# Sign rows on ScalarE for a quarter of a histogram, longer scan chunks, and earlier loads, in a two-layer graph network on one Trainium2 core

### Which function is being tuned?

```python
N, E = 12500, 400000          # nodes, edges; the edges come sorted by dst
# layer 0: sum, maximum and mean of the 32 edge attributes over the edges of each source node
seg_sum = segment_sum(edge_attr, src, N)
seg_max = segment_max(edge_attr, src, N)
cnt     = segment_sum(ones, src, N)                    # the source histogram
h = concat([seg_sum, where(cnt > 0, seg_max, 0), seg_sum / max(cnt, 1), u[0]])
x = layernorm(x + relu(h @ W1 + b1) @ W2 + b2)
# layer 1: two graph convolutions over src -> dst with self loops
deg = 1 + segment_sum(ones, dst, N);  dis = 1 / sqrt(deg)
y = relu(dis * (segment_sum((x * dis)[src], dst, N) + x * dis) @ V1 + c1)
z = dis * (segment_sum((y @ V2 * dis)[src], dst, N) + y @ V2 * dis) + c2
x = layernorm(x + z)
```

### Which lines change?

The low one-hot rows stay as they are. Of the 24 tiles of a group, 18 keep their one-hot high rows; for the other 6 ACT writes sign(key - edge) for 99 half-integer edges, PE multiplies these into a second PSUM bank, and half the differences of its neighbouring columns are added to the counts. ACT also counts a block's edges (sign of the masked row, with a sum). The masks run 8 groups behind the histogram, and its first two groups are written ahead of a wait of DVE. The scan takes 17 chunks (100, 15 times 191, 160) instead of 25 times 125. In the node stage `outputs` comes ahead of the next `turn_features` on PE and waits for the first operation on the former PSUM result rather than for the end of its chain. The first two blocks' histograms of each convolution are loaded earlier.

```diff
-SJ = 125
-SCHUNKS = COLS // SJ
+SJ = 191
+SFIRST, SLAST = 100, 160
+SSIZES = [SFIRST] + [SJ] * 15 + [SLAST]
+SCHUNKS = len(SSIZES)
+LEAD = SUPER - BLOCKS                  # 131 - 123
+BY_SIGN = 6
...
+        ps_above = bank(1, W + 1)
-        agg = area(0, W, D)
+        agg = area(12544 + 9408, W, D)
...
 SP, counts_in(q, b, h):
-                if not at_start(b):
-                    sp.wait_ge(r_built, b + (q * BLOCKS - 1))
+                early = 2 * (b == 0) if at_start(b) else 0
+                if q or not at_start(b):
+                    sp.wait_ge(r_built, b + (q * BLOCKS - 1 + early // 2))
...
-                blocks_with_nodes(sp, lambda b, h: counts_in(q, b, h), nodes_in)
+                blocks_with_nodes(sp, lambda b, h: None if at_start(b) else counts_in(q, b, h), nodes_in)
+                if not q:
+                    for b in range(2):
+                        counts_in(1, b, b)
...
+            for b in range(2):
+                counts_in(0, b, b)
             for q in range(2):
-                sp.wait_ge(m_done, (q + 1) * STEPS)
                 layer(q)
 ACT:
-            paired(act, BLOCKS, keys_out)
+            def signs(s, e):
+                if not at_start(s):
+                    act.wait_ge(a_used, s - 1)
+                for q in range(BY_SIGN):
+                    op = nc.scalar.activation(above[e][:, q, 0:W + 1], edges_at, ACT.Sign, scale=-1.0,
+                                              bias=key_f[:, s, q:q + 1] ...)
+                op.then_inc(a_sign, 1)
+            def edges_counted(b, h):
+                act.wait_ge(p_masked, b + 1)
+                nc.scalar.activation(present[h], masked[h][:, :], ACT.Sign,
+                                     accum_out=edges_of[:, bass.ds(b, 1)]).then_inc(p_counted, 1)
...
+            for s in range(LEAD + 1):
+                signs(s, s % 2)
+            def signs_and_keys(b, h, i):
+                if not (isinstance(b, int) and b + LEAD + 1 >= SUPER):
+                    signs(b + (LEAD + 1), (h + LEAD + 1) % 2)
+                edges_counted(b, h)
+                keys_out(b, h, i)
+            paired(act, BLOCKS, signs_and_keys)
 PE, count(s, e):
+                pe.wait_ge(a_sign, s + 1)
                 for k in range(min(COLS - s * ST, ST) if isinstance(s, int) else ST):
-                    mm = nc.tensor.matmul(ps_src, all_lo[e][:, k // 2, :, k % 2], all_hi[e][:, k // 2, :, k % 2], ...)
+                    if k < ST - BY_SIGN:
+                        mm = nc.tensor.matmul(ps_src, all_lo[e][:, k // 2, :, k % 2], all_hi[e][:, k // 2, :, k % 2], ...)
+                    else:
+                        mm = nc.tensor.matmul(ps_above, all_lo[e][:, k // 2, :, k % 2],
+                                              above[e][:, k - (ST - BY_SIGN), 0:W + 1], ...)
...
             def count_and_turn(b, k, i):
-                count(b, k % 2)
+                count(b + LEAD, (k + LEAD) % 2)
                 turn_keys(b, k)
 PE, node stage:
-                        pe.wait_ge(m_done, g)
+                        pe.wait_ge(m_chain, g * 13 - 12)
...
                 def body(g, h, i):
+                    outputs(g)
                     turn_features(g + 1, 1 - h)
-                    outputs(g)
                     hidden(g + 1)
 DVE, count(s, e): the high rows
-                hots((all_lo[e], all_hi[e]), 2 * PAIRS, ...)
+                for k, o, columns, m, n in ((0, all_lo[e], col2, P, ST // 2), (1, all_hi[e], col2_hi, W, (ST - BY_SIGN) // 2)):
+                    op = V.tensor_tensor(o[:, 0:n], ..., ALU.is_equal)
...
 DVE, mask_block(b, k):
-                V.tensor_scalar(present[:, :], got_dst[k], at, None, ALU.is_equal, ALU.add,
-                                accum_out=edges_of[:, bass.ds(b, 1)]).then_inc(p_counted, 1)
...
-            V.tensor_copy(cnt[:, :], ps_src).then_inc(n_cnt, 1)
+            link(V.tensor_copy(cuts, ps_above))
+            link(V.tensor_tensor(total[:, :], cuts[:, 0:W], cuts[:, 1:W + 1], ALU.subtract))
+            V.scalar_tensor_tensor(cnt[:, :], total[:, :], 0.5, ps_src, ALU.mult, ALU.add).then_inc(n_cnt, 1)
 DVE, scan(g, h): the same operations over n = SSIZES[g] columns; all chunks written out in place of a loop
-            paired(dve, SCHUNKS, scan)
+            for g in range(SCHUNKS):
+                scan(g, g % 2)
```

More of the change, by code:

```diff
@@ L43 @@
 KP = SUPER * ST
-SJ = 125
-SCHUNKS = COLS // SJ
+SJ = 191
+SFIRST, SLAST = 100, 160
+SSIZES = [SFIRST] + [SJ] * 15 + [SLAST]
+SSTARTS = [sum(SSIZES[:g]) for g in range(len(SSIZES))]
+SCHUNKS = len(SSIZES)
 SW = 7
@@ L68 @@
 EPS = 1e-5
+assert sum(SSIZES) == COLS
 assert E % P == 0 and SUPER % 2 and SCHUNKS % 2 and STEPS * SW == W and RT % 2 == 0
@@ L184, in areas @@
             return [area(at + k * step, *shape, dt=dt) for k in range(n)]
-        SCAN = 2 * SJ * D
         col_i = area(35300, P * 2, dt=I32)
@@ L199, in build @@
         masked = areas(23424, 2, 64, P, dt=BF16)
-        present = area(23552, P)
+        present = areas(23552, 2, P, P)
+        above = areas(41900, 2, BY_SIGN * 50, BY_SIGN, 100, dt=BF16)
+        key_f = area(42600, SUPER, BY_SIGN)
+        cuts = area(43470, W + 1)
+        edges_at = area(43580, W + 1)
         numbers = areas(43700, 4, P // 2, P, dt=BF16)
@@ L227, in build @@
         at += 2 * W
-        assert at <= BIGW
-        scan_out = areas(0, 2, SJ * D, SJ, D)
+        assert at <= 41900
         INLEN = (SJ + 1) * ROW
-        scan_in = areas(SCAN, 2, INLEN, INLEN)
-        agg = area(0, W, D)
+        scan_in = areas(0, 2, INLEN, INLEN)
+        scan_out = areas(2 * INLEN, 2, SJ * D, SJ, D)
+        flag, sign, limit = areas(2 * INLEN + 2 * SJ * D, 3, SJ, SJ)
+        assert 2 * INLEN + 2 * SJ * D + 3 * SJ <= BIGW - W * D
         half = [areas(HZ * P // 2 * 2 * h, 2, HZ * P // 2, HZ, P, dt=BF16) for h in range(2)]
         ys = [area(12544 + 9408 * k, W, YW, dt=BF16) for k in range(2)]
+        agg = area(12544 + 9408, W, D)
         at = 12544 + 2 * 9408
@@ L263, in build @@
         high = pair("high", [P, W], F16)
-        flag = sb("flag", [P, SJ])
-        sign = sb("sign", [P, SJ])
-        limit = sb("limit", [P, SJ])
         whole_c = sb("whole_c", [P, SCHUNKS])
@@ L334, in build @@
             "s_low", "s_turned", "s_keys", "s_xready", "s_xpad", "s_xb"))
-        a_onehot, a_used = (sem(n) for n in ("a_onehot", "a_used"))
+        a_onehot, a_used, a_sign, a_key = (sem(n) for n in ("a_onehot", "a_used", "a_sign", "a_key"))
         n_cnt, n_sums, n_chain, n_seed, n_deg, n_root = (sem(n) for n in (
@@ L462, in _, with scan_load @@
                 :, COLS - 1, A:A + 1]).then_inc(c_next, 16)
-            def scan_load(g, h, i):
-                if not at_start(g):
+            def scan_load(g, h):
+                at, n = SSTARTS[g], SSIZES[g]
+                if g >= 2:
                     sp.wait_ge(c_scan, g - 1)
                 sp.dma_start(scan_in[h][:, 0:ROW],
[L468 to L472, removed]
+                             edge_view(by_src)[:, at * ROW:(at + 1) * ROW]).then_inc(c_in[h], 16)
+                sp.dma_start(scan_in[h][:, ROW:(n + 1) * ROW],
+                             edge_view(by_src, 1)[:, at * ROW:(at + n) * ROW]).then_inc(c_in[h], 16)
+            for g in range(SCHUNKS):
+                scan_load(g, g % 2)
             def node_load(mode):
@@ L495, in counts_in @@
             def counts_in(q, b, h):
-                if not at_start(b):
-                    sp.wait_ge(r_built, b + (q * BLOCKS - 1))
+                early = 2 * (b == 0) if at_start(b) else 0
+                if q or not at_start(b):
+                    sp.wait_ge(r_built, b + (q * BLOCKS - 1 + early // 2))
                 sp.dma_start(dst_row[h], dst_rows[bass.ds(b, 1), :].to_broadcast([P, P])).then_inc(r_row[h], 16)
                 for z in range(2):
-                    if not at_start(b):
-                        sp.wait_ge(r_half, b * 2 + (2 * q * BLOCKS - 3 + z))
+                    if q or not at_start(b):
+                        sp.wait_ge(r_half, b * 2 + (2 * q * BLOCKS - 3 + early + z))
                     sp.dma_start(half[h][z].rearrange("p k i -> p (k i)"),
@@ L548, in _ @@
                 if b >= 4:
-                    pool.wait_ge(p_counted, b - 3)
+                    pool.wait_ge(p_masked, b - 3)
                     pool.sem_inc(p_seen, 1)
@@ L622, in keys_out @@
                     "p a k e -> p (a k) e"), ps_keys[h].rearrange("p (k e) -> p k e", e=P)).then_inc(p_keys, 1)
-            paired(act, BLOCKS, keys_out)
+            def signs(s, e):
[3 more added lines that the diff above has]
+                    op = nc.scalar.activation(above[e][:, q, 0:W + 1], edges_at, ACT.Sign, scale=-1.0,
+                                              bias=key_f[:, s, q:q + 1] if isinstance(s, int) else
+                                              key_f[:, bass.ds(s, 1), q:q + 1].rearrange("p a q -> p (a q)"))
+                op.then_inc(a_sign, 1)
[3 more added lines that the diff above has]
```

(107 more changed lines are left out.)

### Where does the old version spend its time?

How to read it: one execution, slowest core, us unless ns; L and a number is a source line. 1 busy time by engine, 2 the same in 40 slices (tenths; PEclk the granted TensorE clock), 3 DMA queues, 4 the chain that set the end, 5 groups by cost and what they waited for, 6 DMA issues and landing times.

```text
span 7801.3 us, 192071 instructions
## 1 busy us (share of the span) xinstructions
PE 5285.4 (68%) x61441; PEld 4560.1 (58%) x61825; DVE 4988.7 (64%) x9111; ACT 2861.9 (37%) x9653; POOL 3571.4 (46%) x3602
## 2 busy tenths in 40 slices
PE   4666666666666666666666510014999999899998
PEld 4655555555555554554555300003999999899988
DVE  7998888888888888888888379985111111112222
ACT  0127777777777776777777400001000000000000
POOL 2447777777777777777777720013111101011101
PEclk9998888888888887888888555555999999999999
DMA  2115555555555555555555246641998988899998
GB/s 80 38 46 154 168 154 157 163 154 164 158 153 167 154 153 167 153 153 167 154 162 159 70 142 255 245 192 35 391 370 338 341 336 316 347 375 367 357 357 322
DMA packets 1173243, 1625.32 MB, mean 208 GB/s; under 512 B 967948, under 2 KB 1066067, under 8 KB 1071638
## 3 DMA queue, kind: packets, MB, share of 16 engines
q1 hardware_dynamic: 1016534, 1039.00, 39.3%
q10 hardware_dynamic: 39024, 497.40, 16.2%
q0 software_dynamic: 116944, 78.84, 4.0%
HBM read 1048.50 MB, written 567.95 MB: 207 GB/s over the span
## 4 chain that ended last, share of the span: by engine, by line
PE 31%; DMA 20%; issue 16%; DVE 16%; ACT 8%; POOL 5%; ACTq 2%; SPq 1%; DVEq 1%; POOLq 0%
PE ps L963 19%; DVE arena L1276 7%; DMA arena<-in_edge_attr 6%; DMA arena<-counts 5%; POOL by_src L568 5%; DVE arena L1086 4%; ACT arena L652 3%; DMA arena<-comb 3%; PE ps L850 3%; DMA by_src<-arena,rank 3%; ACT arena L631 3%; PE ps L820 2%; PE ps L839 2%; DMA summed<-arena,dst_to 2%; PE ps L873 1%
## 5 line engine op out<-in xcount | busy, mean ns | idle before, releaser
L568 POOL DMA_INDIRECT by_src<-arena,rank x3125 | 3002.8, 961 | 1029.5 <-issue 847.1
L1086 DVE TENSOR_TENSOR arena<-ps,arena 128x1568 bf16<-128x1568 bf16 (+3 forms) x2490 | 2466.7, 1040 | 228.4 <-PE ps L850 227.3
L963 PE MATMUL ps<-arena 128*128 128x192 bf16 x24108 | 2063.4, 248 | 124.0 <-DMA arena<-counts 82.8
L963 PEld LDWEIGHTS ps<-arena 128*128 128x128 bf16 x24108 | 2020.0, 99 | 147.1 <-issue 101.4
L652 ACT CAST arena<-ps 128x392 bf16<-128x392 f32 x3936 | 1843.9, 498 | 9.7 <-PE ps L850 1.0
L850 PE MATMUL ps<-arena 128*128 128x98 bf16 x15744 | 1477.6, 231 | 88.7 <-ACT arena L652 47.7
L839 PE MATMUL ps<-arena 128*128 128x98 bf16 x3125 | 737.1, 236 | 1068.9 <-ACT arena L631 1034.8
L599 POOL DMA_INDIRECT summed<-arena,dst_to x246 | 242.6, 986 | 2196.3 <-DVE arena L1441 2164.6
L1434 DVE TENSOR_REDUCE arena<-ps 128x64 f32<-128x192 f32 x246 | 88.0, 358 | 1812.9 <-PE ps L963 1812.9
L850 PEld LDWEIGHTS ps<-arena 128*128 128x128 bf16 x15744 | 1043.5, 111 | 206.1 <-ACT arena L652 143.2
L839 PEld LDWEIGHTS ps<-arena 128*128 128x128 bf16 x3125 | 321.9, 103 | 1427.1 <-ACT arena L631 1376.8
(11 more groups left out here) (221 smaller groups left out, 6202.5 us busy)
## 6 DMA issues: line engine op xcount, KB each, us to landing
arena<-counts SPq DMA_DIRECT2D x492, 1568.0 KB, 10.8
counts<-arena ACTq DMA_DIRECT2D x246, 1568.0 KB
running<-arena ACTq DMA_DIRECT2D x25, 4000.0 KB, 14.5
arena<-comb SPq DMA_DIRECT2D x781, 128.0 KB
arena<-by_src SPq DMA_DIRECT2D x25, 2062.5 KB, 16.5
by_src<-arena,rank POOLq DMA_INDIRECT x3125
arena<-in_edge_attr SPq DMA_DIRECT2D x781, 64.0 KB
arena<-dst_rows SPq DMA_DIRECT2D x246, 64.0 KB, 9.7
```

The costliest lines, as they stand in the source:

```text
L568: nc.gpsimd.indirect_dma_start(out=by_src, out_offset=bass.IndirectOffsetOnAxis(ap=rank[r][:, k:k + 1], axis=0), in_=rows[r][:, k, :], in_ ...
L963: mm = nc.tensor.matmul(ps_out[h], half[h][z][:, k, :], ys[q][:, z * HZ + k, :], start=(z == 0 and k == 0), stop=(z == 1 and k == HZ - 1))
L1086: op = V.tensor_tensor(o[:, z * size:(z + 1) * size], columns[:, :, :].unsqueeze(1).to_broadcast([P, size, m, 2]), key(k).rearrange("p (k ...
```

### What were the times without the change?

| what | value |
|---|---|
| time, median of 3 runs (range) | 7812.98 us (7812.78 to 7829.29) |
| profiled execution: time / span | 7803.09 us / 7801.3 us |
| busy PE, DVE, ACT, POOL | 68%, 64%, 37%, 46% of the span |
| the engine of a stage: 100 to 500 us | DVE busy all the time, granted PE clock 1.00 |
| 4,600 to 5,200 us | DVE busy 98.9%, DMA engines 0.57 to 0.61 |
| 5,300 to 5,400 us (node stage) | DVE 57%, PE 51%, POOL 37%, granted PE clock 0.50 |
| 5,500 to 5,600 us (graph convolutions) | PE 100%, DMA engines 1.00 |
| ACT copy of 128x98 out of PSUM (L631) | 269 ns each |
| ACT copy of the block keys (L621) | 372 ns each |
| first PE matmul of each convolution waits for the block histograms (L963) | 17.3 and 16.7 us |

### What was predicted before the run?

DVE was taken to bound the histogram and scan, busy 100% and 98.9%. Histogram 79 + scan 67 (59 and 8) + node stage 60 + earlier loads 25 = 231 us saved, so 7,582 us, range 7,525 to 7,655.

### What happened to the run time?

Faster: a run takes 2.7% less time than it did.

The changed kernel takes 7608.76 us (7605.96 to 7612.9, 4 runs) against 7821.14 us before (7812.78 to 7829.41, 4 runs): a ratio of 0.9729, 95% interval 0.9712 to 0.9746, or 212 us less. The profiled execution took 7605.96 us with a span of 7604.2 us, 197.1 us under the span before: the profiled execution before was 18 us faster than the median before, so the traces show less than the times.

The account below looks back on a forecast made before the run.

Parts of the forecast that it names:

- the fourth term: Convolutions: earlier loads save most of the 17 us waits at each, the node stage's end hidden behind them: 25 us.
- Histogram: Source histogram: high rows save 40 us, the block's count leaving DVE 34, two groups written during a wait 5: 79 us.
- The early groups: Source histogram: two groups written during a wait of DVE give 5 us.
- Scan: Scan stage: a fixed 0.115 us falls away for 512 scans, 59 us, plus 8 us for flags of eight chunks.
- Node stage: Node stage: DVE's 65.9 us wait for `outputs` nearly all goes as that product runs ahead: 60 us.
- The way to a slower kernel: Histogram: ACT's sign rows at 0.8 us instead of 0.27 become the bound, giving 7,920 us; chance of slower 0.03.
- The rest: Sort and convolutions: stay as they are, adding nothing to the sum.

### Why was the prediction right?

The forecast was 7,582 us, and 7,608.8 us was measured, 27 us above it and inside its range. The main cause is that work and waits of VectorE (DVE) were taken away in three stages that it sets: the source histogram lost 82 to 85 us, the scan 64 us and the node stage 60 us in the traces. With one of them put back alone the kernel took 71, 59 and 59 us more. These three terms held, each within 6 us. Of the 27 us that are missing 17 lie in the fourth term, the earlier loads; some 10 us are left, about as much as executions of one kernel differ by (7813 to 7829 us before).

- **Histogram, forecast 79 us, measured 82 to 85.** The forecast read a round of 3.45 us with DVE 100% busy and took away 0.31 us for six tiles' high rows and 0.28 us for the block's count. The round became 2.88 us against 2.85 forecast. With the high rows of four tiles back on DVE the sort started 27 to 30 us later, with the count back 30 to 33 us later. The early groups gained more than the 5 us forecast: 5.3 us of the 11.2 us wait for the marks is now filled, and the 10.6 us wait of the first mask for its gathered tiles shrank to 2.8 us (5.5 us in other traces of this histogram), because eight groups now run ahead of it. Only the first of these was in the sum.
- **Scan, forecast 67 us, measured 64.** The forecast took 0.115 us as the fixed part of a scan and multiplied it by the 512 scans that fell away. Its own figures (100 us for 272 instructions, less 125 columns of 2.1 ns) give 0.105 us; the two chunk sizes give 0.111 us, which is 57 us, and the flags of eight chunks are the rest. With chunks of 125 columns put back, and nothing else, the stage returned from 568.4 to 630.6 us with DVE 99% busy.
- **Node stage, forecast 60 us, measured 60.** DVE had waited 65.9 us for a product that now runs ahead; 6.2 us of that is left, and a step went from 15.1 to 10.7 us. With the order and the later wait of that product put back, and nothing else, it was 65.9 us again.
- **Earlier loads, forecast 25 us, measured about 8.** This is the term that failed. The forecast took away most of a 17 us wait of PE for block loads ahead of each convolution and held that the end of the node work would be hidden behind the loads. It is not hidden: once the loads are early, PE waits for that end instead. Ahead of the first convolution the wait went from 17.3 us for the loads to 8.8 us for DVE's last node operation. Ahead of the second the one wait for the loads was 12.4 us, of which 4.0 us stay for the same operation; the 16.7 us in the table of the page before add up several waits of that stretch. At most some 17 us were thus to be had in all. The 8 us of the second convolution did not come either: the gap on PE was 35.2 us before and 35.7 us after. The block loads came early, as forecast, but they now lie ahead of a scatter's completion and of a small load that the node work needs. That small load went out 7.5 us after its scatter was issued rather than 2.2 us, and its rows reached DVE 6.2 us later rather than 2.7 us. With the block loads issued behind the small load, and nothing else changed, the gap was 27.0 us.
- **The way to a slower kernel did not open.** The forecast feared sign rows of 0.8 us. Six of them take 1.72 us together, 0.29 us each from start to start, and ACT stayed at 80%.
- **The rest was expected to stay as it was.** In the two profiled executions the sort differs by 17 us, against the gain. In eight traces of the same sort it took 3966 to 3988 us, and with the old histogram 3966 and 3977, so much or all of this is the spread of single executions. But each time a part of the histogram or all of it was put back alone, the total moved 4 to 14 us less than the start of the sort did. So a shorter histogram may cost some 8 us behind it; whether it does stays open.

The lines behind the failed term, first the block products of TensorE from 5,440 to 5,480 us in the kernel before and from 5,241 to 5,281 us in the changed one (count, busy time, mean, and the wait ahead of them):

```profile
L963 PE MATMUL ps<-arena 128*128 128x192 bf16 x197 | 19.4, 268 | 17.3 <-DMA arena<-counts 17.3
...
L1018 PE MATMUL ps<-arena 128*128 128x192 bf16 x203 | 19.0, 261 | 8.8 <-DVE arena L1439 8.8
```

Then between the two convolutions, in the kernel before (its last block product, the scatter, the small load, the node work, the next block product):

```profile
6617.78 7.59 PE L963 MATMUL ps<-arena 128*128 128x192 bf16 x90
...
6630.79 0.97 POOL L599 DMA_INDIRECT summed<-arena,dst_to  x1 [2.97 <-DVE arena L1441]
6632.95 0.38 SPq L481 DMA_DIRECT2D corr<-summed  x1
6635.64 0.62 DVE L1352 TENSOR_TENSOR arena<-arena,dis 128x448 f32<-128x448 f32 x1 [5.65 <-DMA corr<-summed]
...
6660.58 10.14 PE L963 MATMUL ps<-arena 128*128 128x192 bf16 x98 [12.36 <-DMA arena<-counts]
```

### What carries over to other kernels?

Price the removal of a small instruction by the pace of its engine in a window (100 us divided by the count), not by its own duration: consecutive ones overlap, 1,600 scans of 0.451 us less 1,088 of 0.573 us would have promised 97 us, and the stage gave 64. When an engine's work is handed to another, write down the whole round of the receiver and see that it stays under the giver's new round. A wait is worth only what it has above the next one: of 17.3 us for a load 8.4 us went, because PE then waited 8.8 us for the node work. Before a large load is moved forward, look for small transfers on the critical path behind it: here four early loads of 1,568 KB cost as much as they saved until they were put behind one small load.

### What did the runs show of the hardware that was not expected?

**The recorded clock of TensorE and the pace of its products disagree in the kernel before.** In the histogram the kernel before reports a granted clock of 1.00 and the changed kernel 0.67 to 0.72, which looks like a loss. The timeline of the kernel before (start, duration, engine, line; idle time before in brackets):

```profile
303.41 2.14 PE L781 MATMUL ps<-arena 128*128 128x98 bf16 x24 [1.14 <-DVE arena L1086]
```

The timeline of the changed kernel, and its windows (length, busy PE, clock, DMA share, GB/s):

```profile
302.81 1.65 PE L831 MATMUL ps<-arena 128*128 128x98 bf16 x18 [0.55 <-DVE arena L1130]
...
308.65 1.00 PE L831 MATMUL ps<-arena 128*128 128x98 bf16 x18 [1.25 <-DVE arena L1130]
```

```profile
302.00:304.00 2.00, 1.45 (x18) 0.50 0.00 0
...
308.00:310.00 2.00, 1.35 (x26) 1.00 0.00 0
```

A product takes 0.092 us at the granted 0.50 (the level of 1.2 GHz) and 0.056 us at 1.00 (2.4 GHz) in the changed kernel. Before, it took 0.089 us at a reported 1.00, the pace of the lower level. So before, the products of these rounds ran at the lower level. After the change some rounds are at the upper one; in a round at the lower level the pause ahead of a group is now 0.55 us in place of 1.14 us. It made no difference to the time, since DVE sets the round. The Trainium skill, page "TensorE: Matmul & The Clock Gate", section "Seeing it yourself", warns that the recorded clock events can be unreliable on this chip; the pace of the products here agrees.

**More than half of a scan's fixed part goes with its start value.** The 64 scans of one chunk, first two chunks of the run with 125 columns, then a chunk of 191 in the changed kernel:

```profile
4512.26 19.87 DVE L1339 TENSOR_TENSOR_SCAN arena<-arena 128x125 f32<-128x125 f32 x64
...
4533.36 23.79 DVE L1339 TENSOR_TENSOR_SCAN arena<-arena 128x125 f32<-128x125 f32 x64
...
4606.26 32.59 DVE L1339 TENSOR_TENSOR_SCAN arena<-arena 128x191 f32<-128x191 f32 x64
```

The second and the third line differ by 8.80 us for 64 scans of 66 more columns, or 2.1 ns a column; what is left of a scan is a fixed 0.111 us, and the chunk of 160 columns (28.45 us) fits both figures. The Trainium skill, page "VectorE: DVE Perf Modes", section "The TRN2 errata — SBUF-src ops pay a fixed extra latency per instruction", says that a large tile pays the fixed part once and many small ones pay it each time; the three chunk sizes agree. The first chunk is faster at the same shape: 0.310 us a scan against 0.372 us. In the code its scans differ from the others in one thing: they start from a constant, the others from the last column of the chunk before. The first chunk of the changed kernel, with 100 columns, took 16.59 us, and both first chunks leave a fixed part of 0.05 us. So about 0.06 of the 0.111 us go with the start value that is read from memory; no run changed that alone.

**A scatter's completion was held up by loads of another queue.** Between the convolutions the small load waits for the scatter that POOL issues. It went out 7.5 us after the scatter with four loads of 1,568 KB issued ahead, and 2.1 us after it without. The Trainium skill, page "DMA: Bandwidth & Descriptors", section "Queues, rings and completion order", says that a transfer's semaphore increment lands only after every earlier write from the same DMA engine, across its queues. The trace agrees with that, though it does not show which engine held it up, nor whether the scatter's data were late as well because the loads shared the engines.
